# Gate folding one round later, and idle bf16 products on TensorE in the first rounds of a gated cross-attention and expert kernel

## The chip, the cores and the metric

The kernel runs on one core of a Trainium2 chip. The metric is the device time of one execution in microseconds (us); the figure given for a kernel is the median of its runs. Engine names are those of the profile: PE (TensorE, with PEld for its weight loads), DVE (VectorE), ACT (ScalarE), POOL (GpSimd) and SP (SyncE, here the queue that issues most DMAs).

## The reference, cut to what matters

Sixteen batches of 128 tokens (width 128) attend to a context of 77 tokens each, both ways; a gate mixes the two results; then a mixture of 8 experts with the top 2 chosen per token is added.

```python
x = x + tanh(g_xattn[0]) * xattn(layernorm(x), ctx_1024, ...)
x = x + tanh(g_ffn[0])   * ffn(layernorm(x), ...)

# xattn
c2s = softmax(Q_char @ K_sub.T * scale) @ V_sub          # per batch, 128 x 77
s2c = interp(softmax(Q_sub @ K_char.T * scale) @ V_char) # 77 rows, interpolated to 128
gate = sigmoid(concat(c2s, s2c) @ Wg.T + bg)
return gate * c2s + (1 - gate) * s2c

# ffn: 8 experts, top 2 of the gate logits
act = (x @ w0[e].T + b0[e]) * silu(x @ w1[e].T + b1[e])
out = sum over the two chosen e of  softmax(top 2)[e] * (act @ w2[e].T + b2[e])
```

## The kernel before, in words

The program has two parts. In the first (the rounds), the 16 batches go in 8 groups of two through attention, gate, second normalisation and routing; each token's row is scattered by POOL into the list of each of its two experts. In the second, 39 blocks of 128 list rows go through their expert, and the results are gathered and added.

Each engine runs a list of its own, written out by hand, and waits on semaphores; within an engine nothing overtakes. In the rounds, every engine has a loop of 13 iterations `i` that calls its steps for the group `i - lag`; `step(A5, i - 1)` means that round `i` does step A5 of group `i - 1`. "A5(0)" below is step A5 of group 0.

Ahead of the rounds, DVE centres two weight matrices (`Wqk`, L755) and PE multiplies them with two others (L877, L878, then two single-column products, L880). ACT copies the results out (`A1T`, `A2T` at L428, two bias vectors at L431). These products need only the first part of the packed weights. A second fold, `fold_gate` (L883 to L890, five products), multiplies the value weights into the gate's weights; it needs the second part of the packed weights (semaphore `s_pack2`, load at L280), and ACT copies its results in `copy_gate` (L441 to L445). The first user of them is C1a(0), in round 3.

The steps that the text speaks of, by engine:

- PE: A1 (L900, two transposes of the normalised x), A3 (L910, L911, context times folded weights, 154 columns each), A5 (L922, L925, the scores), B4 (L935, L937, probabilities transposed and interpolated), B6 (L947, L949), C1b and C1a (L968, L969; L960, L961), C4, D4, D6, R2 (gate, mix, routing).
- ACT: Lap (L437, normalised x, two rows), A4 (L458, copies A3's result as `Gs`), A2 (L451, copies A1's as `tT`), B2 (L467, L470, exponentials), B5 (L479, copies B4's as `PT`), B7 (L486, copies B6's as `TT`).
- DVE: LSt (L584 to L591, statistics of x), B1 (L601, L602), B3a and B3b (L607 to L615), C3, C5, the second statistics and the routing.
- POOL: two kinds of powers (L365, L369) and four indirect scatters per group (L381).

The order on PE in rounds 1 to 3 is: `fold_gate`, A3(1), A5(0), A1(1), A3(2); then A3(3), B4(0), A5(1), B6(0), A1(2), A3(4), C1b(0); then C1a(0), A3(5), B4(1) and on. On ACT it is: `copy_gate`, A4(0), A2(0), A4(1), Lap(1); then B2(0), A4(2), A2(1), A4(3), B5(0), Lap(2); then B7(0), B2(1) and on.

After the rounds, 100 bf16 products of a constant tile (`OPENERS`, L1042), whose result nobody reads, run on PE ahead of the expert blocks. The constant tile `one16` is made by POOL at L354.

Of the kernel before, what the change touches and what calls it, by code (L numbers as in the profile page):

```python
# [72 lines left out]
def flamingo_kernel(nc, x, ctx_in, ctx_T, wpack, w01, w2, b2, consts, dests, pads, out):  # L73
# [3 lines left out]
    with stack:  # L77
# [3 lines left out]
        def sem(name):  # L81
            return stack.enter_context(nc.semaphore(name))
# [29 lines left out]
        one16 = sb("one16", [128, 128], BF16)  # L112
# [70 lines left out]
        bank = [stack.enter_context(nc.psum_tensor(f"bank{i}", [128, 512], F32)) for i in range(8)]  # L183
# [4 lines left out]
        s_c = [sem(f"in_c{h}") for h in range(2)]  # L188
        s_cT = [sem(f"in_cT{h}") for h in range(2)]
        s_setup = sem("setup_memsets")  # L190
        s_cen = sem("centred_weights")
        s_fold = sem("fold_products")
        s_folded = sem("folded_weights")
# [33 lines left out]
        def step(do, g):  # L227

            if 0 <= g < NG:
                do(g)  # L230

        def once(do, s, now):

            if now:
                do(s)

        lg_ps = bank[7][:, 256:256 + G * E].rearrange("p (q e) -> p q e", q=G)
        rk_ps = bank[1][:, 416:416 + G * E]
# [112 lines left out]
        @block.gpsimd  # L351
        def _(pool):
            pool.memset(halfn[:, :], -0.5).then_inc(s_setup, 1)
            pool.memset(one16[:, :], 1.0).then_inc(s_setup, 1)  # L354
            pool.memset(ones[:, :], 1.0).then_inc(s_setup, 1)
            pool.memset(P1[:, :, :, S:128], 0.0).then_inc(s_setup, 1)
            pool.memset(rs[:, :, :], 1.0).then_inc(s_setup, 1)
            pool.memset(e_i[:, :], 0).then_inc(s_setup, 1)
            pool.memset(r_i[:, :], 0).then_inc(s_setup, 1)
            pool.wait_ge(s_setup, 7)  # L360

            def Lpw(n):
                b0, b1 = SETS[n]
                pool.wait_ge(s_var1, n + 1)
                pool.tensor_tensor(rstd[:, 0, b0:b1], var[:, 0, b0:b1], halfn[:, 0:b1 - b0], ALU.pow).then_inc(s_rstd1, 1)  # L365

            def Dpw(g):
                pool.wait_ge(s_var2, g + 1)
                pool.tensor_tensor(rstd[:, 1, G * g:G * g + G], var[:, 1, G * g:G * g + G], halfn[:, 0:G],  # L369
                                   ALU.pow).then_inc(s_rstd2, 1)  # L370

            def scatter_row(j, k):
                def scatter_batch(g):

                    if (j, k) == (0, 0):
                        if g == 0:
                            pool.wait_ge(s_dst, 1)
                        pool.wait_ge(s_pos, g + 1)
                        pool.wait_ge(s_copy, g + 1)
                        pool.wait_ge(s_wts, g + 1)  # L380
                    pool.indirect_dma_start(  # L381
                        xs, bass.IndirectOffsetOnAxis(ap=pos[:, g, k, j:j + 1], axis=0),
                        rows[:, G * g + j, k, :], None).then_inc(s_scat, 16)
                return scatter_batch


            pool.memset(pad[:, :, :], 0.0).then_inc(s_padz, 1)

            pool.wait_ge(s_pad, 16)
            pool.wait_ge(s_padz, 1)  # L390
            pool.tensor_copy(pad[:, :, D:D + 1].rearrange("p i a -> p (i a)"), pad_i[:, :]).then_inc(s_padm, 1)
            def SC(g):
                for j in range(G):
                    for k in range(2):
                        scatter_row(j, k)(g)

            for i in range(13):
                once(Lpw, 0, i == 0)
                once(Lpw, 2, i == 2)
                step(SC, i - 5)  # L400
                step(Dpw, i - 3)
                once(Lpw, 1, i == 0)

            for j in range(NBLK):
                if j >= NS:
                    pool.wait_ge(s_land[j % NS], 16 * (j // NS))
                pool.wait_ge(s_f10, j + 1)
                pool.indirect_dma_start(  # L408
                    ys, bass.IndirectOffsetOnAxis(ap=xb[:, j, D:D + 1].bitcast(I32), axis=0),
                    yb[:, j, :], None).then_inc(s_land[j % NS], 16)  # L410
# [3 lines left out]
        def _(act):  # L414
# [14 lines left out]
            act.wait_ge(s_fold, 2)  # L429
            for i, dst in enumerate((g1b, g2b)):  # L430
                act.activation(dst, bank[2][:, i:i + 1], ACT.Copy).then_inc(s_folded, 1)  # L431
            act.wait_ge(s_setup, 7)

            def Lap(g):
                act.wait_ge(s_lnb, 1 if g == 0 else 2 if g < 4 else 3)
# [5 lines left out]
            def copy_gate():  # L441
                act.wait_ge(s_fold, 3)
                for i, dst in enumerate((AG1T, AG2T)):
                    act.activation(dst[:, :], bank[5][:, i * D:i * D + D], ACT.Copy).then_inc(s_folded, 1)
                act.activation(bth, bank[6][:, 0:1], ACT.Copy, scale=0.5).then_inc(s_folded, 1)  # L445
# [71 lines left out]
                act.activation(lean[:, g, :, :], gap[:, g, :, :], ACT.Tanh, scale=0.5).then_inc(s_lean, 1)  # L517

            for i in range(13):
                if i == 1:  # L520
                    copy_gate()
                step(B7, i - 3)
                step(B2, i - 2)
                step(A4, 2 * i - 2)
                step(Wth, i - 5)
                step(C2s, i - 3)
                step(A2, i - 1)
                step(C2t, i - 3)
                step(A4, 2 * i - 1)
                step(D5, i - 4)  # L530
                step(B5, i - 2)
                step(Dcp, i - 4)
                step(Lap, i)

# [22 lines left out]
        def _(dve):  # L557
# [185 lines left out]
                                  lean[:, g, :, :], half_p, half_p, ALU.mult, ALU.add).then_inc(s_wts, 1)  # L743


            dve.wait_ge(s_setup, 7)

            def centre_weights():

# [14 lines left out]
                ins.then_inc(s_dst, 1)  # L764

            for i in range(13):
                once(LSt, 0, i == 0)
                if i == 0:
                    centre_weights()
                if i == 1:  # L770
                    set_destinations()
                step(B3b, i - 2)
                once(Lnb, 0, i == 0)
                step(Rpos, i - 5)
                step(Dap, i - 4)
                step(Rcount, i - 5)
                step(C3a, i - 3)
                once(LSt, 2, i == 2)
                step(C3b, i - 3)
                step(C3c, i - 3)  # L780
                once(LSt, 1, i == 0)
                step(B1, i - 1)
                step(Rlog, i - 4)
                step(Rmax, i - 4)
                step(Ridx, i - 4)
                step(C5, i - 3)
                step(Wgap, i - 4)
                step(Roh, i - 4)
                step(Dst, i - 3)
                once(Lnb, 2, i == 3)  # L790
                step(Rboth, i - 4)
                step(Rlate, i - 4)
                step(Dag, i - 3)
                step(Rdest, i - 4)
                step(Dva, i - 3)
                step(B3a, i - 1)
                once(Lnb, 1, i == 0)
                step(Rplace, i - 4)
                step(Wrows, i - 4)

# [71 lines left out]
        @block.tensor  # L872
        def _(pe):

            pe.wait_ge(s_cen, 1)
            Wq2, Wk2 = Wqk[:, 0, :], Wqk[:, 1, :]
            pe.matmul(bank[4][:, 0:D], W["Wk_s"], Wq2, start=True, stop=True)  # L877
            pe.matmul(bank[4][:, D:2 * D], W["Wq_s"], Wk2, start=True, stop=True).then_inc(s_fold, 1)  # L878
            for i, (a, b) in enumerate(((Wq2, V["bk_s"]), (Wk2, V["bq_s"]))):
                ins = pe.matmul(bank[2][:, i:i + 1], a, b, start=True, stop=True)  # L880
            ins.then_inc(s_fold, 1)

            def fold_gate():  # L883

                pe.wait_ge(s_pack2, 16)
                pe.matmul(bank[5][:, 0:D], W["Wv_s"], W["WgT_1"], start=True, stop=True)
                pe.matmul(bank[5][:, D:2 * D], W["Wv_c"], W["WgT_2"], start=True, stop=True)
                pe.matmul(bank[6][:, 0:1], W["WgT_1"], V["bv_s"], start=True, stop=False)
                pe.matmul(bank[6][:, 0:1], W["WgT_2"], V["bv_c"], start=False, stop=False)
                pe.matmul(bank[6][:, 0:1], ident, V["bg"], start=False, stop=True).then_inc(s_fold, 1)  # L890
# [72 lines left out]
            def C1b(g):  # L963
                p = g % 2
                pe.wait_ge(s_tt, g + 1)
                if g >= 1:
                    pe.wait_ge(s_mix, g)
                pe.matmul(bank[5][:, 0:256], W["WvT_s"], TT[:, p, 0, :], start=True, stop=True)  # L968
                pe.matmul(bank[5][:, 256:512], W["WvT_c"], TT[:, p, 1, :], start=True, stop=True).then_inc(s_mixp, 1)  # L969
# [40 lines left out]
                pe.matmul(R, lt16[:, :], hot[:, g, 0:G, :], start=False, stop=True, skip_group_check=True).then_inc(s_rank, 1)  # L1010

            for i in range(13):
                if i == 1:
                    fold_gate()
                step(R2, i - 5)
                step(C1a, i - 3)
                step(A3, 2 * i - 1)
                step(B4, i - 2)
                step(D4, i - 4)
                step(A5, i - 1)  # L1020
                step(D6, i - 4)
                step(B6, i - 2)
                step(C4, i - 3)
                step(A1, i)
                step(A3, 2 * i)
                step(C1b, i - 2)
# [120 lines left out]
```

## Time and profile before

| | us |
|---|---|
| median of 3 runs | 177.41 |
| lowest, highest | 176.29, 178.84 |
| the profiled execution's own time | 177.76 |
| its span (first to last instruction) | 176.0 |
| PE busy | 134.4 (76%) |
| DVE busy | 108.1 (61%) |
| ACT busy | 82.0 (47%) |
| POOL busy | 82.2 (47%) |

The profiled execution is 1.76 us longer than its span. Busy shares are means over two parts with different limits, so the text reads the stretch that the change touches: the timeline and the chain of waits. The chain is followed back from the last instruction; each of its rows gives a start, a length and the work that the program's end hung on at that time.

### The profile page before, as it was taken

The numbers are of one execution on the slowest core, as the hardware profiler recorded it, in microseconds if no ns is written. First come the engines' busy times: TensorE is split into PE (matmuls) and PEld (weight loads), VectorE is DVE, ScalarE is ACT, GpSimd is POOL, SyncE is SP. The second block draws the span as 40 slices with busy tenths as digits, with TensorE's granted clock in tenths as the row PEclk, the third lists the DMA queues.
The fourth block names the chain that finished last, engine by engine and source line by source line (L and its number), as shares of the span: only waits on it lengthen the run. The fifth ranks groups of instructions, "written<-read, shape, count | busy, mean of one in ns | idle before, by whom it ended". The sixth has DMA issues, their size and how long they took to land.

```text
span 176.0 us, 3662 instructions
## 1 busy us (share of the span) xinstructions
PE 134.4 (76%) x1011; PEld 122.1 (69%) x1011; DVE 108.1 (61%) x497; ACT 82.0 (47%) x290; POOL 82.2 (47%) x95
## 2 busy tenths in 40 slices
PE   0477799998988997834298799999999999993000
PEld 0467599996876875723197799899999999992000
DVE  0810553689989999783630147677777777784532
ACT  3215648897967956431020344455545455550000
POOL 5230030002786777878660006656566665657200
PEclk9999999999999999995559889999999999999655
DMA  5999200000110111111176638998989989716386
GB/s 170 318 308 348 55 2 2 4 0 0 50 46 33 46 49 34 46 48 46 50 212 217 185 77 266 295 308 256 258 250 265 268 254 280 221 47 209 110 279 198
DMA packets 23066, 26.87 MB, mean 153 GB/s; under 512 B 3142, under 2 KB 15638, under 8 KB 22790
## 3 DMA queue, kind: packets, MB, share of 16 engines
q1 hardware_dynamic: 19766, 21.39, 41.4%
q0 software_dynamic: 2272, 4.72, 7.7%
q10 hardware_dynamic: 1008, 0.52, 1.0%
q8 instruction: 9, 0.15, 0.3%
q14 instruction: 11, 0.09, 0.2%
HBM read 19.84 MB, written 6.78 MB: 151 GB/s over the span
## 4 chain that ended last, share of the span: by engine, by line
PE 44%; DMA 15%; POOL 12%; issue 9%; SPq 7%; DVE 6%; ACT 3%; DVEq 1%; POOLq 0%
PE bank L1068 16%; POOL xs_lists L381 11%; PE bank L1079 7%; DMA pack<-in_wpack 4%; DMA y_rows<-yb,xb 4%; DMA wb<-in_w 3%; SPq L309 3%; DMA xs_lists<-rows,pos 2%; PE bank L925 2%; DMA yin<-y_rows 2%; PE bank L947 2%; PE bank L922 2%; PE bank L1057 2%; PE bank L910 2%; PE bank L949 2%
## 5 line engine op out<-in xcount | busy, mean ns | idle before, releaser
L408 POOL DMA_INDIRECT y_rows<-yb,xb x39 | 37.4, 959 | 35.0 <-DVE yb L851 29.4
L1068 PE MATMUL bank<-xT,wb 128*128 128x128 f32 x312 | 44.2, 287 | 0.3 <-DMA wb<-in_w 0.3
L1068 PEld LDWEIGHTS bank<-xT,wb 128*128 128x128 f32 x312 | 39.3, 197 | 2.6 <-DMA wb<-in_w 0.5
L381 POOL DMA_INDIRECT xs_lists<-rows,pos x32 | 32.0, 1001 | 12.6 <-issue 9.1
L839 DVE SCALAR_TENSOR_TENSOR aT<-bank,wb,sl 128x128 f32<-128x128 f32 x78 | 23.8, 346 | 21.3 <-ACT sl L547 20.7
L542 ACT ACTIVATE xT<-bank 128x128 f32<-128x128 f32 x39 | 10.8, 278 | 36.4 <-PE bank L1057 36.4
L547 ACT ACTIVATE sl<-bank,wb 128x128 f32<-128x128 f32 x78 | 24.2, 367 | 0.8 <-PE bank L1068 0.7
L1079 PE MATMUL bank<-w_f,aT 128*128 x156 | 23.7, 276 | 0.6 <-DVE aT L839 0.6
L1079 PEld LDWEIGHTS bank<-w_f,aT 128*128 128x128 f32 x156 | 20.6, 193 | 0.8 <-issue 0.8
L847 DVE TENSOR_TENSOR yr<-bank,b_B 128x128 f32<-128x128 f32 x39 | 11.4, 291 | 6.4 <-PE bank L1079 6.1
L369 POOL TENSOR_TENSOR rstd<-var,halfn 128x2 f32<-128x2 f32 x8 | 6.2, 777 | 15.4 <-DVE var L657 15.1
L851 DVE TENSOR_SCALAR yb<-yr,xb 128x128 f32<-128x128 f32 x39 | 12.8, 327 | 0.1
L1057 PE MATMUL bank<-cst,xb 128*128 128x128 f32 x39 | 10.9, 279 | 1.9 <-DMA xb<-xs_lists 1.9
L365 POOL TENSOR_TENSOR rstd<-var,halfn 128x2 f32<-128x2 f32 (+2 forms) x3 | 3.7, 1229 | 15.7 <-DVE var L591 15.7
L601 DVE TENSOR_REDUCE nb<-bank 128x2 f32<-128x154 f32 x8 | 2.6, 319 | 9.8 <-PE bank L925 9.7
L1042 PE MATMUL bank<-one 128*128 128x128 bf16 x100 | 8.0, 260 | 0.0
L1042 PEld LDWEIGHTS bank<-one 128*128 128x128 bf16 x100 | 7.8, 120 | 0.1
L513 ACT ACTIVATE x3T<-bank 128x256 f32<-128x256 f32 x8 | 3.1, 384 | 9.6 <-PE bank L984 9.6
L486 ACT ACTIVATE TT<-bank 128x512 f32<-128x512 f32 x8 | 4.8, 598 | 5.4 <-PE bank L949 5.4
L1057 PEld LDWEIGHTS bank<-cst,xb 128*128 128x128 f32 x39 | 5.7, 145 | 2.2 <-DMA xb<-xs_lists 2.2
L910 PE MATMUL bank<-cT,A1T 128*128 128x154 f32 x16 | 5.2, 420 | 2.4 <-ACT Gs L458 2.4
L437 ACT ACTIVATE xln<-x_res,lnb,rstd 128x128 f32<-128x128 f32 x16 | 7.0, 488 | 0.0
(152 smaller groups left out, 270.6 us busy)
## 6 DMA issues: line engine op xcount, KB each, us to landing
wb<-in_w SPq DMA_DIRECT2D x39, 258.0 KB, 3.5
xb<-xs_lists SPq DMA_DIRECT2D x39, 66.0 KB, 3.1
w_f<-in_w SPq DMA_DIRECT2D x1, 1024.0 KB, 10.3
yin<-y_rows SPq DMA_DIRECT2D x1, 1024.0 KB, 5.5
yin<-y_rows SPq DMA_DIRECT2D x4, 256.0 KB, 3.9
out<-x_res SPq DMA_DIRECT2D x4, 256.0 KB, 2.7
y_rows<-yb,xb POOLq DMA_INDIRECT x39, 3.3
x_res<-in_x SPq DMA_DIRECT2D x1, 512.0 KB, 6.5
```

What stands on the lines that cost most here:

```text
L381: pool.indirect_dma_start(xs, bass.IndirectOffsetOnAxis(ap=pos[:, g, k, j:j + 1], axis=0), rows[:, G * g + j, k, :], None).then_inc(s_scat ...
L408: pool.indirect_dma_start(ys, bass.IndirectOffsetOnAxis(ap=xb[:, j, D:D + 1].bitcast(I32), axis=0), yb[:, j, :], None).then_inc(s_land[j % ...
L542: act.activation(xT[:, j % 2, :], bank[j % 2][:, 0:128], ACT.Copy).then_inc(s_f2, 1)
L547: act.activation(sl[:, j % 3, h * 128:h * 128 + 128], h_bank(j, h)[:, 128:256], ACT.Silu, bias=wb[:, j % NW, 2 * H + 2 + h:2 * H + 3 + h]) ...
L839: dve.scalar_tensor_tensor(aT[:, j % 3, h * 128:h * 128 + 128], h_bank(j, h)[:, 0:128], wb[:, j % NW, 2 * H + h:2 * H + h + 1], sl[:, j % ...
L847: dve.tensor_tensor(yr[:, j % 2, :], bank[6 + j % 2][:, 0:D], b2e, ALU.add).then_inc(s_yr, 1)
L851: dve.tensor_scalar(yb[:, j, :], yr[:, j % 2, :], xb[:, j, D + 1:D + 2], None, ALU.mult).then_inc(s_f10, 1)
L910: pe.matmul(bank[1][:, 0:G * S], A1T[:, :], cTg, start=True, stop=True)
L1042: pe.matmul(bank[0][:, 0:128], one16[:, :], one16[:, :], start=True, stop=True)
L1057: pe.transpose(bank[j % 2][:, 0:128], xb[:, j, 0:D], ident).then_inc(s_f1, 1)
L1068: ins = pe.matmul(h_bank(j, h)[:, n * 128:n * 128 + 128], w, xT[:, j % 2, :], start=True, stop=True)
L1079: ins = pe.matmul(bank[6 + j % 2][:, 0:D], aT[:, j % 3, h * 128:h * 128 + 128], w2_f[:, e, h, :].rearrange("p a n -> p (a n)"), start=(h = ...
```

## The change

- On PE, `fold_gate` moves from the head of round 1 to the head of round 2; on ACT, `copy_gate` moves from the head of round 1 to the place behind B5(0) in round 2. The new wait in C1b(0) keeps `bank[5]`, which both use, from being overwritten early.
- PE gets idle products of `one16` with itself (128x128, bf16, result in `bank[7]`, never read): 60 at the very beginning, as soon as POOL has made the tile, 16 behind the fold's products, 16 in round 1 ahead of A5(0), 16 in round 2 ahead of B4(0).
- The tile gets a semaphore of its own, so the common setup semaphore counts 6 instead of 7. The helper `once` changes its order of arguments; its other callers keep their places.

```diff
+            def idle_products(n):
+                for _ in range(n):
+                    pe.matmul(bank[7][:, 0:128], one16[:, :], one16[:, :], start=True, stop=True)
+
+            pe.wait_ge(s_one, 1)
+            idle_products(60)
             pe.wait_ge(s_cen, 1)
...
             ins.then_inc(s_fold, 1)
+            idle_products(16)
...
                 pe.wait_ge(s_tt, g + 1)
+                if g == 0:
+                    pe.wait_ge(s_folded, 11)
                 if g >= 1:
                     pe.wait_ge(s_mix, g)
                 pe.matmul(bank[5][:, 0:256], W["WvT_s"], TT[:, p, 0, :], start=True, stop=True)
...
             for i in range(13):
-                if i == 1:
-                    fold_gate()
+                once(fold_gate, i == 2)
                 step(R2, i - 5)
                 step(C1a, i - 3)
                 step(A3, 2 * i - 1)
+                once(idle_products, i == 2, 16)
                 step(B4, i - 2)
                 step(D4, i - 4)
+                once(idle_products, i == 1, 16)
                 step(A5, i - 1)
...
             for i in range(13):
-                if i == 1:
-                    copy_gate()
                 step(B7, i - 3)
...
                 step(B5, i - 2)
+                once(copy_gate, i == 2)
                 step(Dcp, i - 4)
                 step(Lap, i)
```

PE from its first product to the scores of the first group, before (the lines are those of this kernel; L877 to L880 are the first fold, L886 to L890 the gate's):

```order
L877 MATMUL bank4<-Wqk,pack 128x128
L878 MATMUL bank4<-Wqk,pack 128x128
L880 MATMUL bank2<-pack,Wqk 128x1 x2
L900 MATMUL bank0<-cst,xln 128x128 x2
L910 MATMUL bank1<-cT,A1T 128x154
L911 MATMUL bank1<-cT,A2T 128x154
L886 MATMUL bank5<-pack 128x128
...
L890 MATMUL bank6<-pack,cst 128x1
L910 MATMUL bank1<-cT,A1T 128x154
L911 MATMUL bank1<-cT,A2T 128x154
L922 MATMUL bank2<-Gs,tT 128x77 x2
```

The same place after the change (lines of the changed kernel: L877 is the idle product, L883 to L886 the first fold, L907 A1, L917 and L918 A3, L929 A5):

```order
L877 MATMUL bank7<-one16 128x128 x60
L883 MATMUL bank4<-Wqk,pack 128x128
L884 MATMUL bank4<-Wqk,pack 128x128
L886 MATMUL bank2<-pack,Wqk 128x1 x2
L877 MATMUL bank7<-one16 128x128 x16
L907 MATMUL bank0<-cst,xln 128x128 x2
L917 MATMUL bank1<-cT,A1T 128x154
L918 MATMUL bank1<-cT,A2T 128x154
L917 MATMUL bank1<-cT,A1T 128x154
L918 MATMUL bank1<-cT,A2T 128x154
L877 MATMUL bank7<-one16 128x128 x16
L929 MATMUL bank2<-Gs,tT 128x77 x2
```

The gate's five products have left the place between A3(0) and A3(1); 60 idle products stand ahead of everything, 16 ahead of A1(0) and 16 ahead of A5(0).

ACT around the copies, before, is `AG1T`, `AG2T`, `vec` (L444, L445) directly behind Lap(0) (L437); after the change they stand behind B5(0) (L480) and ahead of Lap(2) (L438):

```order
L459 ACTIVATE Gs<-bank1,vec 128x154 x2
L480 ACTIVATE PT<-bank3 128x512
L445 ACTIVATE AG1T<-bank5 128x128
L445 ACTIVATE AG2T<-bank5 128x128
L446 ACTIVATE vec<-bank6 128x1
L438 ACTIVATE xln<-x_res,lnb,rstd 128x128 x2
L487 ACTIVATE TT<-bank4 128x512
```

So A4(0) (`Gs`) now follows Lap(0) directly on ACT, and Lap(2) and B7(0) (L487) have the three copies ahead of them.

## Rows read from the trace of the kernel before

**Rows 1.** The page, granted clock in 40 slices of 4.4 us, tenths.

```profile
PEclk9999999999999999995559889999999999999655
```

**Rows 2.** The chain, 0 to 50 us: start us, length us, what.

```profile
4.51 7.16 DMA pack<-in_wpack
...
11.71 0.80 PE bank L886 x2
...
16.11 0.51 PE bank L911 x2
16.62 0.77 PE bank L922 x4
17.39 0.87 PE bank L925 x4
...
20.36 0.56 ACT Gs L458 x2
21.06 0.85 PE bank L910 x2
...
22.42 0.43 PE bank L935 x2
22.85 0.85 PE bank L937 x4
...
27.96 0.26 PE bank L911 x2
...
30.69 0.45 PE bank L937 x4
31.14 0.40 PE bank L922 x4
```

**Rows 3.** Timeline, 0 to 32 us: start, length, engine, line, work [idle before, releaser].

```profile
0.77 0.20 POOL L354 MEMSET one<- 128x128 bf16 x1
...
3.27 0.72 SPq L278 DMA_DIRECT2D cT<-in_ctx_T  x1
...
5.99 0.48 DVE L755 TENSOR_SCALAR Wqk<-pack,shift 128x128 f32<-128x128 f32 x2
...
7.78 0.28 ACT L428 ACTIVATE A1T<-bank 128x128 f32<-128x128 f32 x1 [2.42 <-PE bank L878]
...
8.54 0.87 ACT L437 ACTIVATE xln<-x_res,lnb,rstd 128x128 f32<-128x128 f32 x2
...
14.04 0.28 ACT L444 ACTIVATE AG1T<-bank 128x128 f32<-128x128 f32 x1 [4.62 <-PE bank L890]
...
21.35 1.64 DVE L584 BATCH_NORM_STATS2 stat<-x_res 128x6 f32<-128x128 f32 x8
...
23.69 0.17 DVE L591 TENSOR_SCALAR var<-mv 128x8 f32<-128x8 f32 x1
23.74 0.60 ACT L479 ACTIVATE PT<-bank 128x512 f32<-128x512 f32 x1 [0.61 <-PE bank L937]
...
27.07 0.60 ACT L486 ACTIVATE TT<-bank 128x512 f32<-128x512 f32 x1 [1.97 <-PE bank L949]
```

**Rows 4.** Windows, the 100 idle products of L1042: PE busy, PEld busy, clock, DMA share.

```profile
87.90:92.58 4.68, 4.68 (x45) 4.68 (x46) 0.50 0.80 216
92.58:96.00 3.42, 3.33 (x58) 3.15 (x56) 0.99 0.76 255
```

**Rows 5.** Timeline of PE, 74 to 112 us: two idle times.

```profile
79.18 0.19 PE L1005 MATMUL bank<-hot,one 128*128 128x16 bf16 x1 [1.65 <-DVE hot L713]
...
97.53 0.33 PE L1057 MATMUL bank<-cst,xb 128*128 128x128 f32 x1 [1.61 <-DMA xb<-xs_lists]
```

**Rows 6.** Waits of PE, 28 to 76 us: total, times, longest.

```profile
PE bank L984 <- DVE rows L663: 0.7, 1, 0.7
```

**Rows 7.** DMA issues: the second load of the context, KB, us to landing.

```profile
cT<-in_ctx_T SPq DMA_DIRECT2D x1, 462.0 KB, 5.5
```

**Rows 8.** Timeline of POOL: the first scatter.

```profile
43.58 1.18 POOL L381 DMA_INDIRECT xs_lists<-rows,pos  x1 [1.53 <-DVE pos L732]
```

More of the change, by code:

```diff
@@ L190, in flamingo_kernel @@
         s_setup = sem("setup_memsets")
+        s_one = sem("ones_made")
         s_cen = sem("centred_weights")
@@ L230, in step, with once @@
                 do(g)
-        def once(do, s, now):
+        def once(do, now, *s):
             if now:
-                do(s)
+                do(*s)
         lg_ps = bank[7][:, 256:256 + G * E].rearrange("p (q e) -> p q e", q=G)
@@ L353, in _ @@
             pool.memset(halfn[:, :], -0.5).then_inc(s_setup, 1)
-            pool.memset(one16[:, :], 1.0).then_inc(s_setup, 1)
+            pool.memset(one16[:, :], 1.0).then_inc(s_one, 1)
             pool.memset(ones[:, :], 1.0).then_inc(s_setup, 1)
@@ L359, in _ @@
             pool.memset(r_i[:, :], 0).then_inc(s_setup, 1)
-            pool.wait_ge(s_setup, 7)
+            pool.wait_ge(s_setup, 6)
             def Lpw(n):
@@ L397, in _ @@
             for i in range(13):
-                once(Lpw, 0, i == 0)
-                once(Lpw, 2, i == 2)
+                once(Lpw, i == 0, 0)
+                once(Lpw, i == 2, 2)
                 step(SC, i - 5)
                 step(Dpw, i - 3)
-                once(Lpw, 1, i == 0)
+                once(Lpw, i == 0, 1)
             for j in range(NBLK):
@@ L431, in _ @@
                 act.activation(dst, bank[2][:, i:i + 1], ACT.Copy).then_inc(s_folded, 1)
-            act.wait_ge(s_setup, 7)
+            act.wait_ge(s_setup, 6)
             def Lap(g):
@@ L743, in Wrows @@
                                   lean[:, g, :, :], half_p, half_p, ALU.mult, ALU.add).then_inc(s_wts, 1)
-            dve.wait_ge(s_setup, 7)
+            dve.wait_ge(s_setup, 6)
             def centre_weights():
@@ L766, in _ @@
             for i in range(13):
-                once(LSt, 0, i == 0)
+                once(LSt, i == 0, 0)
                 if i == 0:
@@ L772, in _ @@
                 step(B3b, i - 2)
-                once(Lnb, 0, i == 0)
+                once(Lnb, i == 0, 0)
                 step(Rpos, i - 5)
@@ L777, in _ @@
                 step(C3a, i - 3)
-                once(LSt, 2, i == 2)
+                once(LSt, i == 2, 2)
                 step(C3b, i - 3)
                 step(C3c, i - 3)
-                once(LSt, 1, i == 0)
+                once(LSt, i == 0, 1)
                 step(B1, i - 1)
@@ L789, in _ @@
                 step(Dst, i - 3)
-                once(Lnb, 2, i == 3)
+                once(Lnb, i == 3, 2)
                 step(Rboth, i - 4)
@@ L796, in _ @@
                 step(B3a, i - 1)
-                once(Lnb, 1, i == 0)
+                once(Lnb, i == 0, 1)
                 step(Rplace, i - 4)
```

## The prediction, made before the changed kernel had run

> **What bounds the kernel now.** I read the page first, then the chain of waits, then the timeline of the first 32 us, since the change lies there.
>
> The chain shows two things in the first 28 us. First, the program's end hangs on a DMA until 11.67: the second part of the weights lands then, PE has stood since A3(0), and the five products of `fold_gate` begin at 11.71 [rows 2]. ACT waited 4.62 us for them and starts its copies at 14.04 [rows 3]; A4(0) stands behind the copies on ACT although its input is long there. Second, from there to B7(0) at 27.07 [rows 3] PE works at half speed. The page's clock line prints 9 for these slices [rows 1], but the same pair of products, L911, takes 0.51 us at 16.11 and 0.26 us at 27.96; L937 goes from 0.85 to 0.45, L922 from 0.77 to 0.40 [rows 2]. The openers show the same ratio where the clock is recorded: 45 products in 4.68 us at 0.50 (0.104 us each, 1.2 GHz), 58 in 3.33 us at 0.99 (0.057 us each, 2.4 GHz) [rows 4]. So I go by the durations: the low level holds until about 28 us. The printed 9 I take for a record that has no entry before the first change of level.
>
> On this the Trainium skill ("TensorE: Matmul & The Clock Gate", Part 1) says that the throttled level is the default and activity releases it, and warns that clock events in a trace have been unreliable. It also advises, for modelling, that the ramp costs under 1% of a typical span; by that the clock would be worth at most 1.8 us here. That is the second rival below.
>
> **The change part by part.** I follow the path after the change from the start to B7(0), which stands at 27.07 before. All times are of the profiled execution.
>
> *The 60 idle products.* The tile is made at 0.97 (0.77 + 0.20), `Wqk` at 6.47 (5.99 + 0.48) [rows 3]. PE has nothing else until then. The openers' clock rose 4.68 us after they began [rows 4]; the same here gives 5.65, with 45 done and 15 left at 0.057, so they end at 6.5, just when the fold can start. If the clock rose only later, 60 at 0.104 end at 7.2: 0 to 0.75 us late. I take 0, the nearest row being the openers. That the input loads slow the products isn't seen: the openers ran at these rates with a DMA share of 0.8 [rows 4].
>
> *Fold to A3(0).* ACT's first copy started at 7.78, 1.31 after `Wqk`, of which 0.86 are two products of the L937 kind that halve: -0.43. Lap(0) then ends at 8.98 instead of 9.41 (8.54 + 0.87) [rows 3]. The 16 idle products behind the fold (0.9 us) end at about 8.5: hidden behind ACT's copies and Lap(0); at the low level they take 1.7 and wouldn't be. A1(0) takes 0.22 (transposes like L935, 0.43 at the low level), A3(0) 2 x 0.26 [rows 2], and two handovers some 0.35 (ACT to PE was 0.14 at 20.92 to 21.06 [rows 2]; the drain of a product I put at 0.2): done at 10.1.
>
> *Round 1 without the fold.* A4(0) 0.57, handover 0.14, A3(1) 0.52 at the full level: 11.3. The 16 idle products stand ahead of A5(0), whose input `tT` (A2(0), right behind A4(0) on ACT) is there by about 11.2. So they lie on the path: +0.91, to 12.2. A5(0) takes 0.40 + 0.44 (1.64 before): 13.07. Before it ended at 18.26 (17.39 + 0.87) [rows 2], so 5.2 us are gained here.
>
> *Softmax of group 0.* From the end of A5(0) to `Gs` of A4(2), 18.26 to 20.92 [rows 2], is DVE and ACT work that doesn't change: 2.66, so 15.73, and A3(3) at 15.9. In this time PE does A1(1), A3(2) (0.73) and now `fold_gate` (2.3 us at the low level, 11.71 to 14.04, so some 1.15): done at 14.95, hidden with 0.9 to spare. Its data landed at 11.67. At the low level it is 3.8 in 2.8 and would show by 0.9. A3(2) needs the context's second load, issued at 3.27 [rows 3] and landing 5.5 later [rows 7], so at 8.8: in time.
>
> *Round 2.* A3(3) 0.52 ends at 16.4; the probabilities are ready by then, so the next 16 idle products lie on the path too: +0.91, to 17.3. B4(0) is 0.22 + 0.45 (1.28 before): 18.0. ACT: B5(0) 0.60, then `copy_gate`, about 0.5 (three copies of the kind at 14.04 [rows 3], overlapping), now between B5(0) and Lap(2), then Lap(2) 0.87: 19.9. PE meanwhile does A5(1) (0.84) and B6(0) (about 1.0, it was 1.7), ready at 19.9. So B7(0) starts at 19.9 instead of 27.07: 7.2 us earlier. DVE's third statistics (21.35 to 23.86, 2.5 us [rows 3]) begin behind B3b(0), about 16.3, and end with A5(1) at 18.85: cover just gone, 0 to 0.3 lost at B1(1). C1b(0)'s new wait ends with `copy_gate` at 19.1, before `TT` is there; behind it on PE only C1b(0) and C1a(0) queue, which need `TT` anyway: 0.
>
> As terms: the fold off the path +3.3 (`Gs` could have begun at about 11.25 by the working above at the low level; it stood behind the copies until 14.04 + 0.5), its copies back on it -0.5, two idle groups -1.8, the clock +6.2: together 7.2.
>
> *What is late next.* From 28 us on PE already ran at the full level, so rounds 3 and on keep their length and move as a whole. POOL's first scatter waited 1.53 us for DVE's positions [rows 8], so it moves too, and all behind it. The changed setup counts cost nothing.
>
> **Sum.** Span 176.0 - 7.2 = 168.8; with the 1.76 us around it 170.6. The profiled execution (177.76) was 0.35 above the median, so 170.3 for the median.
>
> **The rivals.**
>
> *1. The clock falls again on the way.* In the trace it falls in the slices from 79 and from 97 us, after idle times of PE of 1.65 and 1.61 us [rows 1, 5]; no idle time of over 0.7 us lies between 28 and 76 [rows 6], where it holds. My path leaves PE waits of about 0.9 us at 9.9 and 15.0: between the two, nearer the side that holds. If it fell at 10.8 and stayed low to B7(0), the pieces behind lose 5.1 us, the two idle groups 1.5 and the fold 0.9: all is gone, 177.7. If it comes back halfway, 173.9. I take 173.9.
>
> *2. The clock is worth little.* By the 1% ramp above, only 1.8 of the 6.2 us come: 7.2 - 4.4 = 2.8, time 174.7. As a mechanism: the rounds would be held by ACT and DVE, and faster products only wait longer. For it: 2.66 us of softmax and 0.87 of Lap stand on the path whatever PE does. Against it: between 21.06 and 27.07 the chain is nearly all PE [rows 2].
>
> *3. The clock doesn't rise, the idle products cost: slower.* This decides if the level stays low past 6.5 and in the gaps. Then the 60 end 0.75 late and the first 16 push A1(0) by 1.25 in all; the two others cost 2 x 1.67; `fold_gate` shows by 0.9; the copies cost 0.5; gained are 3.3: 2.7 slower, 180.1. Against it: the openers raised the clock with the same products [rows 4].
>
> *4. A later stage takes it back.* POOL's 32 scatters form a queue of their own. If that bound the end, 177.4. Against it: its start waited for DVE [rows 8].
>
> **How the numbers follow.** The forecast 0.70; rival 1 0.15; rival 2 0.06; rival 3 0.05; rival 4 0.04. About 2% either way is what a measurement of this kernel tells from no change, so the bounds are 173.9 and 180.9. Faster: 0.70, half of rival 1 and a part of rival 2, 0.81. Slower: the far part of rival 3, 0.03. Same: 0.16. The forecast's own range is 168.6 (copies hidden, 0.5, and the run's scatter of 0.7%) to 172.0 (0.75 late start, 0.3 at B1(1), same scatter). The whole range reaches up to 174.7, rival 2 and the nearer half of rival 1: 168.6 to 174.7.
>
> **What would show it right or wrong.** Right: idle products at 0.104 and then 0.057 before 6.5; L918 pairs at 0.26 from A3(0) on; A4(0) directly behind Lap(0); B7(0) at 19.9; idle products right ahead of A5(0) and B4(0) with their inputs waiting; the first scatter at 36.4. Wrong: products of 0.5 in rounds 1 and 2 (rivals 1, 3), long PE waits for ACT there (rival 2), the first scatter early but the last not (rival 4).

## The result, and the profile after

The changed kernel takes 171.43 us (median of 4 runs, 171.10 to 172.15); the kernel before 176.85 (4 runs, one more than above, 175.80 to 178.84). The ratio is 0.972, with a 95% interval of 0.965 to 0.979. Here and below, ratios and intervals compare only those executions of a kernel that are within 1.5% of its fastest, while medians are over all of them. The forecast was 170.3, with a range of 168.6 to 174.7.

| us, profiled execution | before | forecast | after |
|---|---|---|---|
| own time | 177.76 | 170.6 | 171.10 |
| span | 176.0 | 168.8 | 169.3 |
| A5(0) ends | 18.26 | 13.07 | 13.22 |
| B7(0) starts | 27.07 | 19.9 | 20.23 |
| first scatter | 43.58 | 36.4 | 36.68 |

The chain of the changed kernel over its first 37 us, which answers to [rows 2, 8] (L877 is the idle product; L917, L918 are A3, formerly L910, L911; L932 is the second half of A5; columns: start, length, what):

```profile
1.03 5.82 PE bank L877 x60
...
9.84 0.68 ACT Gs L459 x2
...
10.65 0.50 PE bank L917 x2
11.15 0.26 PE bank L918 x2
11.41 0.89 PE bank L877 x16
...
12.76 0.45 PE bank L932 x4
...
16.02 0.50 PE bank L917 x2
16.52 0.26 PE bank L918 x2
16.78 0.89 PE bank L877 x16
...
36.68 1.18 POOL xs_lists L382
```

The DMA of the weights, which led this chain before [rows 2], is gone from it. The second product of A3, 0.51 before [rows 2], shows 0.26, and the two idle groups stand on the path with 0.89 each. The timeline of the same kernel has the moved fold and its copies, answering to L886 and to the ACT row at 14.04 [rows 2, 3]:

```profile
13.80 0.38 PE L893 MATMUL bank<-pack 128*128 128x128 f32 x2
...
14.61 0.36 PE L897 MATMUL bank<-pack,cst 128*128 128x1 f32 x2
...
16.02 0.50 PE L917 MATMUL bank<-cT,A1T 128*128 128x154 f32 x2 [1.05 <-ACT Gs L459]
...
18.88 0.27 ACT L445 ACTIVATE AG1T<-bank 128x128 f32<-128x128 f32 x1
...
20.23 0.60 ACT L487 ACTIVATE TT<-bank 128x512 f32<-128x512 f32 x1
```

The five products lie in the softmax's wait, which is still 1.05 us long behind them: they cost nothing. Their data now lands 8.1 us after an issue at 4.90, at 13.0, with 0.8 to spare.

So the path came out as worked out, within 0.5 us at these places. The profiled spans differ by 6.7 us. The medians differ by only 5.4, though, and the experiments had to say why, and which part of the change earns it.

### The profile page after: what moved, and what is told of

The parts are those of the page before. It is cut to its first block, busy times and chain, and to the rows that moved or that the text cites. A ratio compares the mean times of both kernels' runs of the same rounds, so it can differ in the third digit from the quotient of the medians.

```text
span 169.3 us, 3879 instructions
## 1 busy us (share of the span) xinstructions
PE 135.0 (80%) x1119; PEld 122.9 (73%) x1119; DVE 108.0 (64%) x497; ACT 81.6 (48%) x290; POOL 81.9 (48%) x95
## 4 chain that ended last, share of the span: by engine, by line
PE 59%; POOL 10%; DVE 8%; DMA 8%; issue 7%; ACT 4%; DVEq 1%; SPq 0%; POOLq 0%
PE bank L1078 24%; PE bank L1089 10%; POOL xs_lists L382 9%; PE bank L877 4%; DMA xs_lists<-rows,pos 3%; PE bank L1067 3%; DMA yin<-y_rows 2%; PE bank L954 2%; PE bank L932 2%; PE bank L929 2%; PE bank L956 2%; PE bank L917 2%; PE bank L1000 1%; PE bank L944 1%; DMA y_rows<-yb,xb 1%
## 5 line engine op out<-in xcount | busy, mean ns | idle before, releaser
L1078 PE MATMUL bank<-xT,wb 128*128 128x128 f32 x312 | 44.9, 289 | 0.0
L1078 PEld LDWEIGHTS bank<-xT,wb 128*128 128x128 f32 x312 | 40.0, 201 | 2.3 <-issue 0.2
L370 POOL TENSOR_TENSOR rstd<-var,halfn 128x2 f32<-128x2 f32 x8 | 6.2, 776 | 13.5 <-DVE var L657 13.2
L877 PE MATMUL bank<-one 128*128 128x128 bf16 x108 | 9.0, 259 | 1.0 <-POOL one L355 1.0
L877 PEld LDWEIGHTS bank<-one 128*128 128x128 bf16 x108 | 8.6, 121 | 1.1 <-POOL one L355 1.0
L1052 PE MATMUL bank<-one 128*128 128x128 bf16 x100 | 7.3, 247 | 0.0
L1052 PEld LDWEIGHTS bank<-one 128*128 128x128 bf16 x100 | 7.2, 113 | 0.1
L438 ACT ACTIVATE xln<-x_res,lnb,rstd 128x128 f32<-128x128 f32 x16 | 7.0, 491 | 0.0
L977 PE MATMUL bank<-TT,pack 128*128 128x256 f32 x16 | 5.4, 418 | 1.9 <-ACT TT L487 1.9
```

Source lines behind the costliest of these rows:

```text
L877: pe.matmul(bank[7][:, 0:128], one16[:, :], one16[:, :], start=True, stop=True)
L1052: pe.matmul(bank[0][:, 0:128], one16[:, :], one16[:, :], start=True, stop=True)
L1078: ins = pe.matmul(h_bank(j, h)[:, n * 128:n * 128 + 128], w, xT[:, j % 2, :], start=True, stop=True)
```

## The experiments

Two measures are used. The median over runs is what counts; the start of the first scatter in the profiled execution marks the end of what the change touches and is finer. The stretch from the last scatter to the end holds none of the change, and still took from 82.8 to 85.4 us over the twelve profiles below and the two above, with no order by kernel (85.2 and 83.0 for the kernel before, 85.4 and 83.2 for the changed one); single times carry this. C1b(0) is the first product on `TT` (L968 before); the last two columns are C1b(0) and the first scatter of the profile.

| kernel | median (runs) | ratio to before, 95% | C1b(0) | scatter |
|---|---|---|---|---|
| before | 176.85 (4) | | 28.06 | 43.58 |
| before again | 174.71 (10) | 0.994 (0.989 to 0.999) | 26.19 | 41.99 |
| changed | 171.43 (4) | 0.972 (0.965 to 0.979) | 21.05 | 36.68 |
| changed again | 171.03 (7) | 0.977 (0.972 to 0.982) | 20.94 | 36.56 |
| fold only | 171.26 (4) | 0.980 (0.969 to 0.992) | 22.46 | 38.10 |
| fold only again | 171.44 (7) | 0.981 (0.975 to 0.987) | 25.50 | 41.14 |
| idle only | 179.81 (4) | 1.028 (1.017 to 1.040) | 30.54 | 46.34 |
| idle only, wait filled | 177.76 (4) | not given | 28.33 | 44.13 |
| no gap groups | 169.55 (4) | 0.968 (0.949 to 0.986) | 20.60 | 36.23 |
| first gap group only | 169.87 (4) | 0.962 (0.950 to 0.973) | 23.79 | 39.30 |
| gap groups doubled | 172.26 (4) | 0.984 (0.971 to 0.997) | 23.41 | 38.97 |
| before, softmax wait filled | 175.78 (10) | 0.990 (0.983 to 0.997) | 25.88 | 41.67 |
| groups ahead of waits | 168.99 (4) | 0.959 (0.951 to 0.967) | 19.66 | 35.31 |
| the same again | 168.38 (6) | 0.963 (0.957 to 0.968) | 19.64 | 35.27 |

Kernels compared ran on one chip with their own runs of before, so ratios, not medians, go across groups of runs; for "idle only, wait filled" no ratio is given. The kernel before against itself gave 0.994 with an interval that misses 1: less than 1% is not told apart here.

**Fold alone.**

```diff
-            idle_products(60)
...
-            idle_products(16)
...
-                once(idle_products, i == 2, 16)
...
-                once(idle_products, i == 1, 16)
```

> The fold moves, no idle product is left. Theory A (the terms of the prediction): TensorE stays at 1.2 GHz into round 2 or 3 as in the kernel before; gained are 3.3 us of the fold less 0.5 for the copies and 0.9 because the fold at the low level no longer fits into the softmax: 1.9 us, ratio to before 0.989, C1b(0) (L968 of the kernel before) starts near 26. Theory C (the clock is worth little, the fold is nearly all of the gain): as fast as the changed kernel or faster by the 1.8 us of its idle groups, ratio 0.96 to 0.97.

Neither. The ratio, 0.980 (0.969 to 0.992), isn't told apart from that of the whole change (0.972), nor from Theory A's 0.989. In the profile C1b(0) came at 22.46, not near 26 as A has it, and the first scatter is 1.4 us later than the changed kernel's, not up to 1.8 earlier as C has it. Its timeline (L915 and L916 are A3, L894 is the fold):

```profile
16.21 0.72 PE L916 MATMUL bank<-cT,A2T 128*128 128x154 f32 x2
...
17.87 0.37 PE L894 MATMUL bank<-pack 128*128 128x1 f32 x2
...
18.32 0.51 PE L915 MATMUL bank<-cT,A1T 128*128 128x154 f32 x2
18.66 0.42 PE L916 MATMUL bank<-cT,A2T 128*128 128x154 f32 x2
```

A timeline row counts a product's drain too, so 0.72 here is 0.51 in the chain and 0.42 is 0.26. TensorE came up to 2.4 GHz on the way through the moved fold, by 18.3, without any idle product, nearly 10 us earlier than in the kernel before. Was this the fold, or this execution?

**Idle products alone.**

```diff
-                once(fold_gate, i == 2)
+                once(fold_gate, i == 1)
...
-                once(copy_gate, i == 2)
+                once(copy_gate, i == 1)   # at the head of round 1
```

> All idle products stay, the gate folding is back at the head of round 1. Theory A: the clock is up from 6 us and stays; TensorE waits for the second part of the weights until 11.7, the fold takes 1.15, so the copies of A3(0)'s result end at 13.95 instead of 10.52, and 0.5 us of copies leave round 2: 2.9 us slower than the changed kernel, ratio to before about 0.986. Theory B (the clock falls again where TensorE stands for long): the wait from 9.8 to 11.7 drops it, and the rounds run at 1.2 GHz again: no faster than before, ratio 1.0 or above.

Theory B: all four executions (178.8 to 180.6) are slower than the seven of the kernel before beside them (173.8 to 178.0). Its chain (L893 is the fold, L918 A3, L877 idle), and below it two windows (stretch, length, busy us and count of PE, PEld, DVE, ACT, POOL, then the granted clock, DMA share, GB/s):

```profile
4.49 9.01 DMA pack<-in_wpack
13.54 0.49 PE bank L893 x2
...
17.43 0.51 PE bank L918 x2
17.95 1.71 PE bank L877 x16
...
25.13 1.71 PE bank L877 x16
```

```profile
13.75:14.00 0.25, 0.25 (x4) 0.25 (x4) 0.00 (x0) 0.00 (x0) 0.00 (x0) 1.00 1.26 373
...
14.25:14.50 0.25, 0.25 (x4) 0.25 (x3) 0.00 (x0) 0.00 (x0) 0.00 (x0) 0.50 0.88 240
```

TensorE stood 3.93 us for the weights, and 0.6 us after it had begun to work again, at 14.1, the clock fell to 1.2 GHz. The two idle groups cost 1.71 us each, close to the 1.67 that the prediction put on them at the low level. So idle products without the moved fold make this kernel slower. The weights also landed 1.8 us later here (13.5) than in the first profile of before, and that is part of the 2.8 us by which the first scatter is later. They landed as late (13.6) in the first profile of the fold alone, which has no idle product, so idle products aren't needed for it.

**No groups in the gaps**, the 60 at the beginning kept; and later **only the first group**, behind the fold's first products.

```diff
-            idle_products(16)                        # kept in the second kernel
...
-                once(idle_products, i == 2, 16)
...
-                once(idle_products, i == 1, 16)
```

> The fold moves and the 60 idle products at the beginning stay; the three groups of 16 are left out. Theory A: the clock stays up without them, as TensorE never stands for over 1.7 us; the two groups on the path save 0.9 us each, so 1.8 us faster than the changed kernel, ratio to before about 0.962. Theory B: the clock falls in one of the gaps between 7.5 and 17 us; pieces of 0.5 us for the L911 pair come back, and the kernel is 2 to 5 us slower than the changed one, ratio 0.985 to 1.0.

> The changed kernel with only the 60 products at the beginning and the 16 behind the fold's first products; nothing ahead of A5(0) and B4(0). If the 16 are what holds the clock through the wait for A1(0): L911 pairs at 0.26 throughout, the first scatter near 35.0. If the wait for A3(1) alone drops it (theory B): pairs of 0.51 in rounds 1 and 2 as with no groups at all, first scatter near 36.2.

Without groups the clock fell, as the windows show (columns as above):

```profile
8.00:10.00 2.00, 0.93 (x6) 0.73 (x6) 1.40 (x11) 0.89 (x4) 0.45 (x1) 1.00 1.14 322
10.00:12.00 2.00, 1.18 (x6) 1.21 (x6) 0.32 (x4) 1.03 (x3) 0.87 (x1) 0.75 1.01 279
12.00:14.00 2.00, 2.00 (x11) 1.66 (x10) 0.31 (x2) 1.43 (x4) 0.00 (x0) 0.50 1.19 308
14.00:16.00 2.00, 1.95 (x16) 1.86 (x14) 0.51 (x3) 1.63 (x10) 0.00 (x0) 0.90 0.97 360
```

It fell at about 11.0 and was back at about 14.4, in time: the 1.8 us saved outweigh the low stretch by 0.45 us at the first scatter. With the first group only it fell two microseconds later, at 13.3, and stayed low for ten:

```profile
11.27 0.42 PE L918 MATMUL bank<-cT,A2T 128*128 128x154 f32 x2
...
13.30 0.66 PE L907 MATMUL bank<-cst,xln 128*128 128x128 f32 x2 [0.77 <-ACT xln L438]
...
14.27 0.72 PE L918 MATMUL bank<-cT,A2T 128*128 128x154 f32 x2
...
23.50 0.46 PE L918 MATMUL bank<-cT,A2T 128*128 128x154 f32 x2
```

That profile's first scatter is 2.6 us later than the changed kernel's, yet other executions of it took as little as 167.5 us (167.53 to 172.06). So Theory B has the mechanism of these two profiles: with all three groups the clock held in two profiles, with none or one it fell. Its price did not come. It put the kernel without groups 2 to 5 us behind the changed one; the ratios, 0.968 (0.949 to 0.986) and 0.962 (0.950 to 0.973), aren't told apart from 0.972. Without the later groups the kernel gambles: the granted clock of a whole execution was 0.890 in the slowest of either kernel (171.80 and 172.06 us) and 0.915 and 0.914 in the fastest (167.96 and 167.53).

**Groups doubled.**

```diff
-            idle_products(16)
+            idle_products(32)
...
-                once(idle_products, i == 2, 16)
+                once(idle_products, i == 2, 32)
...
-                once(idle_products, i == 1, 16)
+                once(idle_products, i == 1, 32)
```

> The three groups have 32 products instead of 16. Theory A: the two in rounds 1 and 2 lie on the path, 16 x 0.056 = 0.89 us each; the one behind the fold then ends about 0.6 us after the input of A1(0) is there: 2.4 us slower than the changed kernel, ratio to before about 0.985. Theory C (ACT and DVE hold the rounds, TensorE's time there is covered): as fast as the changed kernel within 0.5 us.

Theory A: the first scatter is 2.3 us later (38.97 for 36.68), 2.4 were expected. In the chain the groups of 32 lie with twice the length:

```profile
11.89 1.79 PE bank L877 x32
...
18.16 1.79 PE bank L877 x32
```

**Before once more, and before with its softmax wait filled.**

```diff
+            pe.wait_ge(s_setup, 7)
             pe.wait_ge(s_cen, 1)
...
+                if i == 2:
+                    idle_products(10)
                 step(A3, 2 * i - 1)
```

> The kernel before once more, for a second profile: the median ratio is 1.0 within 1%. If the clock's first rise differs between executions, the first L911 pair of 0.26 starts elsewhere than at 27.96, and the first scatter moves by the same amount from 43.6; if it doesn't, both are where they were within 0.2 us.

> The kernel before (fold at the head of round 1, nothing at the beginning), with one addition: 10 idle products ahead of A3(3), where TensorE waits 1.1 us for the first softmax (19.9 to 21.06). Theory D (TensorE's clock comes up as soon as its work is without holes; the moved fold helps mainly by filling the softmax wait): the L911 pairs reach 0.26 some 3 us earlier, before 25, C1b(0) starts at 25 to 26.5 instead of 28.06, the first scatter at 41 to 42.5 instead of 43.6, ratio about 0.99. Theory A (the fold's own 3.3 us are its gain, the clock is another matter): nothing moves, C1b(0) at 28, ratio 1.0.

The second profile of before answers the main question, at least in kind. Its timeline of PE (L886 the fold, L911 A3, L968 C1b):

```profile
12.89 0.79 PE L886 MATMUL bank<-pack 128*128 128x128 f32 x2 [1.65 <-DMA pack<-in_wpack]
...
20.37 0.72 PE L911 MATMUL bank<-cT,A2T 128*128 128x154 f32 x2
22.23 0.50 PE L910 MATMUL bank<-cT,A1T 128*128 128x154 f32 x2 [1.14 <-ACT Gs L458]
22.57 0.42 PE L911 MATMUL bank<-cT,A2T 128*128 128x154 f32 x2
...
26.19 0.70 PE L968 MATMUL bank<-TT,pack 128*128 128x256 f32 x2
```

The same program had its first rise of the clock in the softmax wait, before 22.2, not at 27.96: C1b(0) came 1.9 us earlier although the weights had landed 1.2 us later. Why the rise came at different times isn't shown. In the kernel with the wait filled, the clock was up by 20.0 in its profile, ahead of the added products, so that run tells nothing of them; its ratio isn't told apart from that of before against itself. Theory D stays untested by it.

**Groups ahead of the waits** instead of behind them.

```diff
+                once(idle_products, i == 1, 12)
+                once(idle_products, i == 2, 14)
                 step(A3, 2 * i - 1)
-                once(idle_products, i == 2, 16)   # ahead of B4(0)
...
-                once(idle_products, i == 1, 16)   # ahead of A5(0)
```

> The changed kernel with the two idle groups on the path moved ahead of the waits: 12 products ahead of A3(1), where it waited 0.85 us for ACT, and 14 ahead of A3(3), where it waited 1.05 us; none ahead of A5(0) and B4(0). Theory A: the clock stays up and both groups are off the path: first scatter 1.5 to 1.8 us earlier than the 36.7 of the changed kernel, so 35.0, ratio to before about 0.96. Theory E (the groups cost nothing where they stood, ACT holds the rounds): first scatter at 36.7 as in the changed kernel.

Theory A, a little short: the first scatter is 1.37 us earlier (1.5 to 1.8 were expected). The timeline:

```profile
9.54 0.83 PE L877 MATMUL bank<-one 128*128 128x128 bf16 x12
10.56 0.50 PE L917 MATMUL bank<-cT,A1T 128*128 128x154 f32 x2 [0.18 <-ACT Gs L459]
...
12.93 0.41 PE L907 MATMUL bank<-cst,xln 128*128 128x128 f32 x2 [0.77 <-ACT xln L438]
...
14.77 0.94 PE L877 MATMUL bank<-one 128*128 128x128 bf16 x14
15.55 0.48 PE L917 MATMUL bank<-cT,A1T 128*128 128x154 f32 x2
```

Of ACT, the input of A3(3):

```profile
14.18 0.66 ACT L459 ACTIVATE Gs<-bank,vec 128x154 f32<-128x154 f32 x2
```

The 12 products fill what was a wait of 0.85 and leave 0.18 of it: they cost nothing. The 14 do not fit. PE now stands 0.77 us for Lap(1) at 12.93, a wait that the old group had covered, and so comes to them late. The input of A3(3) was there at 14.98 (14.18 + 0.66, and the handover of 0.14), but PE began A3(3) at 15.55, so by this estimate the 14 products still cost 0.57 us.

**The last four, on one chip.** The changed kernel, the fold alone, the groups ahead of the waits, all unchanged from above; and idle products alone with the wait for the weights filled:

```diff
+                once(idle_products, i == 1, 40)
                 once(fold_gate, i == 1)
```

> The changed kernel once more, beside the next two: 171.4 as before, all runs within 1.5 us, as its clock is up and held in every execution; the first scatter at 36.7.

> The fold move alone once more, more runs. If the time at which the clock first rises differs from execution to execution (theory F), its runs spread over 3 us or more, the L911 pair of 0.26 first appears elsewhere than at 18.8, and the median lies at 171 to 173, within 1% of the changed kernel: the idle products then buy little on the median and mostly a narrower spread. If the terms of the prediction hold in the mean (theory A), the median is 175.

> The changed kernel with its two later groups ahead of TensorE's waits, once more and on the chip of the changed kernel: 1.4 us at the first scatter (35.3 for 36.7) should be 1.4 to 2.4 us of the median, and no execution as slow as the changed kernel's median.

> All idle products with the fold at the head of round 1, as in the run that was slower than before, and 40 more idle products ahead of the fold, where TensorE waited for the second weights from 9.8 to 13.5. Theory B (that run lost because the clock fell in this wait): the clock holds, L911 pairs stay at 0.26, the idle groups take 0.9 instead of 1.7 each, the first scatter comes at 40 to 41.5 instead of 46.3, ratio to before 0.98 to 1.0. Theory G (the idle products cost what they take whatever the clock does): still 2% or more slower than before, first scatter at 45 or later.

The changed kernel repeats to 0.1 us at the first scatter (36.56 for 36.68); its runs spread over 168.8 to 171.3, 2.5 us and not 1.5. The clock at the beginning isn't the reason: the profiled execution is the 168.81, and what it gains on the first profile's 171.10 lies behind the last scatter (83.2 us from there to the end, 85.4 in the first). The fold alone agrees with theory F: in this profile the clock came up over six us later than in the first,

```profile
18.65 0.86 PE L915 MATMUL bank<-cT,A1T 128*128 128x154 f32 x2
19.31 0.72 PE L916 MATMUL bank<-cT,A2T 128*128 128x154 f32 x2
...
24.86 0.54 PE L915 MATMUL bank<-cT,A1T 128*128 128x154 f32 x2
25.24 0.42 PE L916 MATMUL bank<-cT,A2T 128*128 128x154 f32 x2
25.50 0.59 PE L975 MATMUL bank<-TT,pack 128*128 128x256 f32 x2
```

and the first scatter was at 41.14 instead of 38.10. Its runs go from 171.1 to 176.1, the median (171.44) is 0.4 us from the changed kernel's (171.03), and the intervals overlap (0.975 to 0.987 and 0.972 to 0.982). Groups ahead of the waits beat the changed kernel: 168.38 for 171.03, intervals apart (0.957 to 0.968 and 0.972 to 0.982), and its slowest run (168.91) lies below the other's median. That is 2.65 us; 1.3 of it stands at the first scatter, and where the rest is isn't shown. Against the kernels without the later groups (0.968 and 0.962) its ratio of 0.963 tells nothing.

With the wait filled, the kernel with idle products alone has a median of 177.76 for 175.2 of before, but its four executions run from 174.74 to 178.09, so whether it is slower than before stays open. Its timeline, and a window (columns as above):

```profile
12.40 0.49 PE L893 MATMUL bank<-pack 128*128 128x128 f32 x2 [0.53 <-DMA pack<-in_wpack]
...
14.92 0.50 PE L917 MATMUL bank<-cT,A1T 128*128 128x154 f32 x2 [1.24 <-ACT Gs L459]
15.26 0.42 PE L918 MATMUL bank<-cT,A2T 128*128 128x154 f32 x2
15.52 1.85 PE L877 MATMUL bank<-one 128*128 128x128 bf16 x16
...
22.61 1.91 PE L877 MATMUL bank<-one 128*128 128x128 bf16 x16
```

```profile
15.50:16.00 0.50, 0.50 (x8) 0.48 (x6) 0.00 (x0) 0.28 (x1) 0.00 (x0) 0.58 0.99 395
```

The clock held through the filled wait and through the wait of 1.24 us for the copies behind it (0.42 at 15.26, where the run before had 0.72 at 17.23), which is B's point. It fell at 15.6, 0.7 us after that wait had ended, and again in round 2, so both idle groups ran at the low level as in the run before (1.85 and 1.91 us). The first scatter (44.13) lies between the two expectations: filling the wait for the weights moves the first fall, and doesn't hold the clock.

## Why the prediction was right, and where not

**The path.** Right, place by place, for the execution that it was worked out on. The 60 products took 5.82 us from 1.03 on and delayed the fold's first product to 6.69 (6.5 forecast); over all profiles they took 4.86 to 6.10, the clock rising at different times in them. The fold is hidden in the softmax's wait with 1.05 us to spare (0.9). The two groups cost 0.89 each (0.91) and doubling them showed the price once more. DVE's third statistics lost nothing at B1(1), ahead of which DVE waited 0.41 us for PE. The copies' 0.5 doesn't show: B7(0) started at 20.23, and ahead of it Lap(2), behind the copies, ended at 20.14 and B6(0) on PE at 20.20. The later stages moved as a whole: first scatter 6.9 us earlier, last scatter 7.0 (83.88 after, 90.85 before).

**The terms.** The two profiles with a late rise give them apart: from before (43.58) to the fold alone (41.14) is 2.4, and 2.8 less the 0.9 by which the fold shows at the low level, 1.9, was the working; from there to the changed kernel (36.68) is 4.5, and clock less groups was 6.2 - 1.8 = 4.4. One sum of the prediction is off: the upper end of the forecast's own range adds up to 172.5 (170.3 + 0.75 + 0.3 + 1.2), not 172.0; nothing hangs on it.

**The size that was wrong** is the clock's term, +6.2, taken as a property of the kernel. It is one of an execution: before's first rise came at 27.96 in one profile and before 22.2 in the next, the fold alone had it by 18.3 and at 24.9. With the early rises the idle products gain 38.10 - 36.68 = 1.4 at the first scatter, not 4.4, so that with the groups' 1.8 added back the clock is worth 3.2, not 6.2. Against the second profile of before the whole change gains 5.3 there, not 6.9. The fold's term isn't fixed either: the weights landed 1.2 us later in that profile, which makes it 4.5 (3.3 + 1.2) by estimate, and with 0.5 for the copies and 1.8 for the groups leaves 3.1 for the clock.

This is probably one reason why 7.2 was forecast and the medians moved by 5.4, and by 4.2 on the last chip. Another is the stretch behind the last scatter, which was 2.1 us longer in the first profile of before than in the second; the shares aren't shown. That the path fitted to 0.5 us is in part luck: from the second profile of before the same change is worth 1.6 us less. On the median the moved fold isn't told apart from the whole change; what the idle products add there is within the noise. With them no execution of eleven was above 172.15 (first chip) and 171.34 (last chip), where the fold alone reached 174.93 and 176.06. Of the last, 3.0 us against the first fold-alone profile (5.3 in all) stand at the first scatter and go with the late rise; the rest lies behind the last scatter and outside the span, where the idle products change nothing.

**Rival 1** (the clock falls again) was weighed by the wrong measure. I compared the longest idle time of PE with those ahead of two falls that the trace held, 1.6 us [rows 5], and put the danger there. With no groups the clock fell with no wait longer than 1.2 us, among several short ones. In the two profiles of the changed kernel it didn't happen; the kernel that lost the clock differs from it by the three groups alone.

**Rival 2** (the ramp is worth little, the Trainium skill's advice in "TensorE: Matmul & The Clock Gate", Part 1). Between the profiles of the fold alone and of the changed kernel the clock decides 3.2 to 6.3 us of some 175 (the 1.4 and 4.5 above with the groups' 1.8 added back), so 1.8% to 3.6%: the advice fails here, even for the early rise. The Trainium skill also says in the same part that the rise varies from run to run; the two profiles of before agree (27.96, and before 22.2), and this was the sentence to draw on. **Rival 3** (slower) needed the low level in the groups; with the fold back in round 1 it came about, at 1.71 us a group and 179.8 us. **Rival 4** didn't occur: the last scatter moved as far as the first.

## What to carry to other kernels

A price taken from one trace is a price of that execution: where a clock's rise is in it, look at a second trace of the same kernel before putting the term into the sum. Idle products belong ahead of a wait, not behind it, and shorter than the wait that is left there: 12 ahead of a wait of 0.85 us cost nothing, and 14 ahead of one that had shrunk still cost some 0.57. The kernel with both beat the changed one (168.4 for 171.0); that it beats leaving these groups out isn't shown. And take the real holes out first: the moved fold alone isn't told apart from the whole change on the median, and idle products alone made the kernel slower.

## What the hardware showed that was not expected

- The granted clock of a trace prints full speed ahead of its first recorded change: in all profiles the first slices show 9, while in the kernel before equal products took twice their later time there (0.51 and 0.26 us). Only behind a first fall, as in the kernel without groups, do its entries (0.75, 0.50, 0.90) follow the durations.
- The clock fell out of stretches in which PE stood for no more than 1.2 us at a time (no groups: about 11.0 us; first group only: about 13.3), and in the second case was back only at 23.5, though PE worked without a wait all that time.
- A fall can come when the wait is over and PE works again: 0.6 us behind the wait of 3.93 for the weights, 0.7 us behind that of 1.24 for the copies, 0.2 us behind that of 0.85 in the kernel without groups.
- The second load of the weights landed between 11.6 and 13.6 us in these profiles, with the same loads ahead of it; the scattered rows landed 4.07 to 5.86 us after the last scatter. These spreads, 2.0 and 1.8 us, are of the size of the differences between kernels above.
